# A deformable convolution with two layers: the cover's turn, the shift's matmuls and half of the second layer's vector work change places in the order of a stage

## The diff under test

Five moves, no instruction more or less. `second_layer(s - 8, 1)` of VectorE moves from between `combine(s + 1, 0)` and `split` to k = 8, between `combine(s, 8)` and `combine(s + 1, 0)`. `turn_cover(s)` of TensorE moves from before `turn_samples(s, 0)` to behind `offsets(s + 1)`. `add_shift(s)` moves from k = 4 of stage s to k = 0 of stage s + 1, between `turn_samples` and the last tap of stage s. `copy_cover(s)` of ScalarE moves from the end of stage s - 1 into k = 0 of stage s, behind the products of tap 2, and its guard against overwriting the cover now asks for all taps of the stage before.

```diff
@@ vector
-                    if s >= NG + 1 and k == 6:
-                        second_layer(s - NG - 1, 0)
+                    if s >= NG + 1 and k in (6, 8):
+                        second_layer(s - NG - 1, (6, 8).index(k))
...
                 if s + 1 < G:
                     combine(s + 1, 0)
-                if s >= NG + 1:
-                    second_layer(s - NG - 1, 1)
-                if s + 1 < G:
                     if s + LAG + 1 < G:
                         split(s + LAG + 1)
                     combine(s + 1, 1)
@@ scalar
             def copy_cover(s):
                 act.wait_ge(v_turned, s + 1)
                 if s >= 1:
-                    act.wait_ge(tap_done, K * (s - 1) + 5)
+                    act.wait_ge(tap_done, K * s)
...
             copy_z(1)
-            copy_cover(0)
...
                         products(s + 1, k + 2 - K)
+                    if k == 0:
+                        copy_cover(s)
...
-                    if k == K - 1 and s + 1 < G:
-                        copy_cover(s + 1)
@@ tensor
             for s in range(G):
-                turn_cover(s)
                 for k in range(K):
                     turn_samples(s, k)
                     if k == 0:
                         if s >= 1:
+                            add_shift(s - 1)
                             tap(s - 1, K - 1)
                         if s + 1 < G:
                             if s >= NG + 1:
                                 pe.wait_ge(u_copied, s - NG)
                             offsets(s + 1)
+                        turn_cover(s)
...
-                        if k == 4:
-                            add_shift(s)
...
+            add_shift(G - 1)
             tap(G - 1, K - 1)
```

## What the kernel has to compute

```python
def deform(x):                                   # layer 0, on gn(x)
    off = pw(dw7x7(x)); msk = pw(dw7x7(x))       # 18 offsets and 9 masks per pixel
    ys, xs = base + off[:, :, 0], base + off[:, :, 1]
    sampled = bilinear(x, ys, xs) * msk          # 9 taps, corners outside the image count 0
    return einsum("bckhw,ock->bohw", sampled, weight) + bias

def haar(x):                                     # layer 1, on gn(x)
    cH, cV, cD = haar_details(x)
    enhanced = concat([x, up(cH), up(cV), up(cD)], axis=1)   # up: bilinear, factor 2
    y = einsum("bchw,oc->bohw", enhanced, conv_w)
    return relu((y - mean(y)) * rsqrt(var(y) + 1e-5) * gamma + beta)   # over batch and pixels

x = x + deform(gn(x))                            # gn: 32 groups, no affine part
x = x + haar(gn(x))
```

## Where the time went without the edit

| | |
|---|---|
| time, median of 3 | 3825.67 us (3821.69 to 3828.14) |
| profiled execution, its own time | 3825.67 us, span 3823.9 us |
| TensorE busy | 3538.9 us (93%), in 500 to 2500 us 1988.8 of 2000 |
| VectorE busy | 2957.7 us (77%) |
| ScalarE busy | 1919.4 us (50%) |
| GpSimd busy | 2268.3 us (59%); idle 811.3 us until a combine freed its slot |
| mean busy share of the 16 DMA engines, 1500 to 2500 us | 0.86 |
| granted TensorE clock, mean of the span | 0.969 |

### Profiler output for the unedited kernel

How to read it: one execution, slowest core, us unless ns; L and a number is a source line. 1 busy time by engine, 2 the same in 40 slices (tenths; PEclk the granted TensorE clock), 3 DMA queues, 4 the chain that set the end, 5 groups by cost and what they waited for, 6 DMA issues and landing times.

```text
span 3823.9 us, 48341 instructions
## 1 busy us (share of the span) xinstructions
PE 3538.9 (93%) x15780; PEld 2448.0 (64%) x15780; DVE 2957.7 (77%) x7820; ACT 1919.4 (50%) x4220; POOL 2268.3 (59%) x1804
## 2 busy tenths in 40 slices
PE   5999999999999999999999999999999999998810
PEld 4666667666767666767666666766676667674500
DVE  4887878878887888787888787888888788878542
ACT  1555554545454555555555555454545454544332
POOL 2767766666665665666666666666566666667100
PEclk9999999999999999999999999999999999999955
DMA  5798898878887888888888888888988788887489
GB/s 182 269 336 310 318 333 288 319 273 315 287 313 273 316 311 294 298 297 297 301 310 303 292 301 310 288 291 298 327 283 316 268 294 292 304 276 285 182 340 412
DMA packets 348907, 1137.96 MB, mean 298 GB/s; under 512 B 36976, under 2 KB 108272, under 8 KB 348528
## 3 DMA queue, kind: packets, MB, share of 16 engines
q0 software_dynamic: 254464, 924.96, 69.2%
q1 hardware_dynamic: 94192, 209.91, 14.4%
HBM read 1057.65 MB, written 77.07 MB: 297 GB/s over the span
## 4 chain that ended last, share of the span: by engine, by line
PE 77%; DMA 9%; DVE 6%; POOL 4%; issue 2%; ACT 2%; SPq 0%; ACTq 0%; DVEq 0%
PE bank L979 33%; PE bank L944 23%; PE bank L968 9%; PE bank L1006 5%; DMA slots<-in_table,idx 4%; PE bank L1016 4%; POOL slots L369 4%; DVE comb L531 3%; PE bank L996 2%; DMA result<-slots 1%; DMA result<-x1r 1%; PE bank L954 1%; ACT z_s L772 1%; DMA result<-comb 1%; DMA result<-upad 1%
## 5 line engine op out<-in xcount | busy, mean ns | idle before, releaser
L369 POOL DMA_INDIRECT slots<-in_table,idx x1792 | 2260.6, 1261 | 1285.7 <-DVE comb L531 811.3
L531 DVE SCALAR_TENSOR_TENSOR comb<-slots,wts,comb 128x256 f32<-128x256 f32 (+1 forms) x5376 | 2175.1, 477 | 265.1 <-ACT comb L786 256.2
L979 PE MATMUL bank<-samp,w_def 128*128 128x448 f32 x4032 | 1607.4, 542 | 0.0
L979 PEld LDWEIGHTS bank<-samp,w_def 128*128 128x128 f32 x4032 | 756.5, 191 | 585.2 <-issue 567.5
L801 ACT ACTIVATE samp<-bank,nrm_n 128x448 f32<-128x448 f32 (+1 forms) x1008 | 583.9, 608 | 881.1 <-PE bank L968 874.4
L786 ACT ACTIVATE comb<-slots,wts 128x256 f32<-128x256 f32 (+1 forms) x1792 | 811.3, 510 | 423.1 <-DMA slots<-in_table,idx 420.5
L944 PE MATMUL bank<-win_h,w_zh 128*128 128x480 f32 x1568 | 643.0, 410 | 11.5 <-DVE slots L614 6.2
L944 PE MATMUL bank<-win_h,w_zl 128*128 128x480 f32 x1568 | 597.7, 381 | 0.0
L944 PE MATMUL bank<-win_l,w_zh 128*128 128x480 f32 x1568 | 595.8, 380 | 0.0
L968 PEld LDWEIGHTS bank<-ident,comb 128*128 128x128 f32 x3584 | 413.6, 142 | 183.7 <-issue 128.5
L968 PE MATMUL bank<-ident,comb 128*128 128x128 f32 x3584 | 487.3, 277 | 39.7 <-DVE comb L531 21.4
(11 more groups left out here) (128 smaller groups left out, 1699.2 us busy)
## 6 DMA issues: line engine op xcount, KB each, us to landing
slots<-in_table,idx POOLq DMA_INDIRECT x1792, 6.6
xres<-in_x SPq DMA_DIRECT2D x56, 448.0 KB, 7.5
x_d<-x1r SPq DMA_DIRECT2D x56, 448.0 KB, 10.2
y_d<-ybuf SPq DMA_DIRECT2D x112, 224.0 KB, 6.1
ahead<-in_x SPq DMA_DIRECT2D x49, 448.0 KB, 4.6
raw<-in_x SPq DMA_DIRECT2D x40, 448.0 KB, 8.9
slots<-y_d SPq DMA_DIRECT2D x15, 784.0 KB, 7.6
slots<-x_d SPq DMA_DIRECT2D x10, 784.0 KB, 9.1
```

Of the source, the lines that this page charges most:

```text
L369: pool.indirect_dma_start(slots[0:rows, t % SLOTS, :, :].rearrange("p a c -> p (a c)"), None, table.rearrange("e a c -> e (a c)"), bass.In ...
L531: ins = v.scalar_tensor_tensor(comb[0:rows, t % COMBS, :], slots[0:rows, t % SLOTS, corner, :], wts[0:rows, s % RING, corner // 2, corner ...
L979: ins = t.matmul(out_ps[(2 * s + m) % 3][:, 0:GP], w_def[:, c, k, m * P:(m + 1) * P], samp[:, n % 3, c, :], start=(k == 0 and c == 0), sto ...
```

## Timing with the edit

The edit cost 2.8% of the run time.

| | before | after |
|---|---|---|
| time, median | 3826.47 us (3821.69 to 3828.14) | 3933.35 us (3925.72 to 3935.46) |
| ratio | | 1.0277, interval 1.026 to 1.0295 |
| TensorE busy, 1500 to 2500 us | 995.2 us | 969.7 us |
| TensorE busy in the whole span, 15780 matmuls in both | 3538.9 us of 3823.9 | 3566.5 us of 3932.6 |
| VectorE waits before the ybuf addition, put down to "issue" | 1.5 us, once | 235.0 us, 46 times |

The change makes the kernel 107 us slower. The work is the same: 48341 instructions before and after.

What follows compares the result with a forecast made beforehand. It took TensorE as the bound in the repeating stretch. 3825.7 + 117 of waits - 5 at the cover's turn gave near 3938 us; with late gathers as risk it predicted 3942 us, range 3895 to 3995.

Steps and rivals of the forecast that it cites:

- a chain: VectorE at a stage boundary: matmuls end 1941.97, then addition, statistics and combines end 1948.12, against TensorE at 1945.69.
- the price of one wait: TensorE before the first turn of a stage: waits about 2.4 us for VectorE's late combines.
- The number of stages: The wait before the first turn was put in each of 48 stages with a second layer: + 117 us.
- The moved turn of the cover: TensorE's wait before the cover's turn: at best all 12.2 us go; some 5 us were taken off.
- few microseconds of late gathers as risk: At each stage boundary: four slots come free about 7 us later, so gathers may come late, a few microseconds on top.
- the likeliest case: Whole kernel: 3942 us, against a sum near 3938; chance of slower 0.92.
- The rival outcome: First turn of a stage: TensorE comes late enough to hide VectorE's combines, 12.2 us go, 3813 us; chance of faster 0.05.

## Afterwards

### Why the prediction was right

**The main cause.** VectorE's second half of layer two was moved ahead of the combines of the next stage's tap 0, but it needs TensorE matmuls that end some 6 us after VectorE gets there. VectorE now stands still for them (235.0 us in 46 places), the combines end late, and TensorE, which had no gap there in the stage looked at, waits 2.29 us before the first turn in 35 of 47 stages. That is 80 of the 107 us between 3826.47 and 3933.35 us. Most of the rest is TensorE's own work made slower: it is busy 3566.5 us in place of 3538.9 with the same 15780 matmuls. With VectorE's move undone and all the others kept the kernel took 3831.92 us. With the move kept and the matmuls one tap earlier on TensorE it took 3842.03, and with them one tap later 4209.48. The cause is therefore not the new order of VectorE as such but that it no longer fits the order of TensorE.

**The sum.** The prediction added up a chain: end of the matmuls, addition 0.62, statistics 0.63, twelve combines 4.90, against the time at which TensorE comes to the first turn. This gave 2.4 us, and 2.29 us were measured, with 0.62, 0.63 and 4.82 us for the three terms. So the mechanism and the price of one wait were right. The number of stages was not: the prediction multiplied by 48 and had 117 us, but the last of these stages has no first turn behind it, and in twelve others something else covers the late combines. And the prediction had no term for slower matmuls, 27.6 us. What the profiles show is 80 us of waits at the first turn and 28 us of slower matmuls, with 12.2 us of waits for z_s gone and 11.4 us of waits for sample copies come in their place: 107 us. That the predicted 3942 us is only 9 us above the measured 3933 is luck in this respect: a count that was 37 us too high stood against a term of 28 us that was missing.

**The moved turn of the cover.** The prediction credited 5 us of the 12.2 us for which TensorE had waited in front of it, and doubted the rest, since ScalarE is late there for other reasons. The credit came to about 1 us, by the two waits just named. With only the moves on TensorE and ScalarE in place the wait for z_s was gone and the wait for sample copies rose from 18.2 to 37.3 us; the kernel took 3831.92 us against 3827.79. In such a stage of the kernel before, starting at 1693.33 us, ScalarE was held up 4.62 us by a late gather, then copied z_s, then two pieces of the window, and only then the last tap's samples; TensorE waited 0.29 us for z_s and then 1.64 us for the samples. Whoever no longer waits for the first waits for the second.

**What the prediction did not see.** It treated the parts of the change as terms that add, and they do not. VectorE's move alone cost 156 us (3983.24 us), more than the whole change: some 60 us of waits at the first turn (1.75 us in 34 stages), 66 us of a second wait before the turn of tap 3 (about 2.5 us in 26 stages), behind gathers that came late, and 36 us of slower matmuls. The moves on TensorE and ScalarE, worth nothing alone, take 50 us off that. One reason is that the shift's matmuls (1.5 us) and the cover's turn (0.7 us) now stand between the first turn and that of tap 3, so that TensorE gets there later. In the stages compared this was 2.0 us, but the combines were also done 1.2 us earlier, and why stays open. With the shift alone put back to k = 4 the kernel took 3957.7 us, and the second wait was seen again, in eight stages. The prediction's "few microseconds of late gathers as risk" pointed at this and entered the likeliest case with about 4 us in all; in the full change, with the other moves in place, the second wait did not show.

**The rival outcome.** The prediction's way to a faster kernel was that TensorE would come late enough to hide VectorE's combines. In the stage shown it reached the first turn just when it was expected: the tap in front started 0.88 us after the turn of tap 8 and took its 3.0 us, as before. But in twelve of the 47 stages the rival holds: in six TensorE comes later because 32 short matmuls of the second layer (3.73 us) stand before the first turn, with no wait at all, and in six ScalarE's sample copies come later still than the combines.

### What to carry to other kernels

When an instruction is moved ahead in one engine's order, look up in the timeline when its last operand is ready on the other engine, not only whether the engine has idle time there: VectorE was busy 77% of the span and still put 2.29 us a stage on a TensorE that was 93% busy. Then count in how many stages the wait can stand: one stage looked at gave 48 times 2.4 us, and it was 35 times 2.29. If such a move is wanted, move the producer as well; one tap earlier on TensorE took back 91 of 107 us. A wait that the list of waits puts down to "issue" can be a wait for matmuls: here VectorE's 235.0 us fell to 3.4 us when they came one tap earlier. And compare TensorE's busy time for the same matmuls, not only its waits.

The Trainium skill, Perfetto Trace Analysis, section Optimization Strategy, says to look for the gaps of the most contended engine and for the semaphore behind each, and then to make that dependency start sooner. The repeated gap of 2.29 us at L964 and the run with earlier matmuls follow just that line.

### What the runs showed of the hardware that was not expected

**The clock after a wait.** With the second layer's matmuls one tap later, TensorE waited 6.17 us in each of 47 stages, and the turn behind the wait took 1.97 us in place of 1.09 in 46 of them; in the stage looked at the granted clock was 0.50, the lower level of 1.2 GHz, for these 2 us. A wait of 2.29 us, in the changed kernel, was followed by slower matmuls in 13 of 35 stages and by none in the others. Two such stages after the wait (us; PE, PEld, DVE, ACT and POOL busy with counts; granted clock; DMA share; GB/s):

```profile
1148.80:1150.80 2.00, 1.97 (x9) 1.97 (x10) 2.00 (x4) 0.76 (x2) 1.79 (x1) 0.51 0.51 199
1668.40:1670.40 2.00, 1.94 (x11) 1.51 (x12) 1.97 (x6) 1.18 (x3) 1.70 (x2) 1.00 0.73 236
```

So a wait can cost more than its length: 27.6 us more busy time beside 81 us more idle time in the changed kernel, and, with waits of 6.17 us, another 85 us more busy beside some 190 us more idle. The Trainium skill, TensorE: Matmul & The Clock Gate, section HAM oscillation, describes the array falling back to its lower clock when it is left idle between bursts of matmuls; the rows agree, with 0.50 after 6.18 us.

**GpSimd's issues held by VectorE.** An issue of a gather mostly takes 0.94 us. Those that took much longer mostly end 0.81 us after a row of the timeline ends in which VectorE's instructions have two inputs in SBUF: 144 of the 149 issues of more than 3 us with VectorE's part moved alone, within 0.03 us. There are 84 issues of more than 3 us in the kernel before and 116 in the changed one. Timeline of VectorE with its part moved alone, in a stretch with three long issues (2.43 us from 1354.49, 3.26 us from 1357.23, 5.63 us from 1360.79):

```profile
1355.02 1.09 DVE L458 TENSOR_TENSOR win_l<-raw,win_h 128x896 fp32r<-128x896 f32 x1
1356.03 3.65 DVE L531 SCALAR_TENSOR_TENSOR comb<-slots,wts,comb 128x256 f32<-128x256 f32 x9
...
1360.78 4.83 DVE L531 SCALAR_TENSOR_TENSOR comb<-slots,wts,comb 128x256 f32<-128x256 f32 x12
```

The three rows end at 1356.11, 1359.68 and 1365.61 us; the issues of 2.43, 3.26 and 5.63 us end at 1356.92, 1360.49 and 1366.42, each 0.81 us later. In the kernel before, an issue that starts at 1968.33 and takes 5.63 us ends 0.81 us after the combines that run without a gap from 1964.75 for 8.40 us. The Trainium skill, SBUF — State Buffer, section Who interferes with whom, says that a VectorE instruction with two inputs in SBUF contends with a GpSimd instruction that reads SBUF, and calls the port pair that they share an exclusive lock. These rows agree in the main: the issue is held while VectorE works through such instructions. They do not agree everywhere: the issue that ends at 1356.92 is over in the middle of combines that began at 1356.03, and at 1373.11 an issue took 0.94 us in the middle of combines that run from 1372.65 to 1375.54. What decides whether an issue is held, and how long, stays open, and with it why the long issues are missing in the shown stage of the full change.
